# A decoder on one core: slot attention computed on transposed queries and keys, and the first weights of several stages issued a stage earlier

### What does this kernel compute?

```python
q = (hs @ Wq.T).reshape(B, T, H, DK)          # H = 16, DK = DV = 128
k = (hs @ Wk.T).reshape(B, T, H, DK)
q = _rope(q, cos, sin).transpose(0, 2, 1, 3)
k = _rope(k, cos, sin).transpose(0, 2, 1, 3)
v = (hs @ Wv.T).reshape(B, T, H, DV).transpose(0, 2, 1, 3)
s = hs @ Ws1.T @ Ws2.T + bs2                  # M = 64 slots
s = jnp.clip(s, -CLAMP, CLAMP).reshape(B, T, H, M).transpose(0, 2, 1, 3)
z = jax.lax.cumlogsumexp(s, axis=2)
es = jnp.exp(s)
enz = jnp.exp(-z)
mask = jnp.tril(jnp.ones((T, T), dtype=bool))
A = jnp.einsum('bhtd,bhjd->bhtj', q, k) * scale
A = jnp.where(mask, A, 0.0)
ok = enz * jnp.einsum('bhtj,bhjm->bhtm', A, es)
qv = jax.nn.softmax(ok, axis=-1)
W2 = jnp.einsum('bhtm,bhjm->bhtj', qv * enz, es)
W2 = jnp.where(mask, W2, 0.0)
o = jnp.einsum('bhtj,bhjd->bhtd', W2, v)
g = (hs @ Wg.T).reshape(B, T, H, DV)
o_n = o * jax.lax.rsqrt(jnp.mean(o * o, axis=-1, keepdims=True) + EPS) * g_norm_weight
o_g = o_n * (g * jax.nn.sigmoid(g))
return o_g.reshape(B, T, H * DV) @ Wo.T
```

### Which lines change?

A class `Ahead` holds buffers and loads of a later stage. The stage ahead allocates them on the other side of the on-chip memory and issues the loads behind (in `bit_ffn`: instead of) its own; the later stage waits for one semaphore where it first needs them. It is applied to l0s, l0f, l1f, l2f and l3x (their weights, for l0s and l3x the context too) and to the query weight alone of l1a and l2a. Tables, biases of other stages and the remaining weights of l1a and l2a are still loaded by their own stage. l1s, l3s, l2x and l3f are not loaded ahead.

```diff
     def __exit__(self, kind, value, trace):
         self.ctx.close()
+        if self.early:
+            self.early.ctx.close()
+            self.sems.append(self.early.loaded)
         if kind is None:
             self.nc.all_engine_barrier()
             self.nc.clear_and_free_semaphores(self.sems)
...
+class Ahead:
+    def __init__(self, core, name, side):
+        self.nc, self.name, self.side, self.ctx = core.nc, name, side, ExitStack()
+        self.loaded = core.nc.alloc_semaphore(f"{name}_loaded_ahead")
+        self.tensors, self.loads = {}, []
+        core.ahead[name] = self
+    def add(self, name, shape, src):
+        self.tensors[name] = self.ctx.enter_context(self.nc.sbuf_tensor(f"{self.name}_{name}", shape, F32, side=self.side))
+        self.loads.append((self.tensors[name], src))
+    def issue(self):
+        for dst, src in self.loads:
+            self.nc.sync.dma_start(dst[:], src).then_inc(self.loaded, 16)
+    def wait(self, engine):
+        engine.wait_ge(self.loaded, 16 * len(self.loads))
...
+def small_head_ahead(core, layer, side):
+    ahead, name = Ahead(core, f"l{layer}s", side), f"l{layer}s"
+    for n in ("wq", "wk", "wv"):
+        ahead.add(n, [P, DC, D], chunked(core.dram[f"{name}_{n}"], D))
+    ahead.add("ctxT", [P, DC, TOK], chunked(core.dram["ctxT"], TOK))
+    return ahead
...
+def bit_ffn_ahead(core, layer, side):
+    ahead, name, dram = Ahead(core, f"l{layer}f", side), f"l{layer}f", core.dram
+    ahead.add("lanes", [16, D * 1024 // 16], dram[f"{name}_lanes"])
+    ahead.add("w1", [P, DC, 2048], chunked(dram[f"{name}_w1"], 2048))
+    ahead.add("w2", [P, 8, D], chunked(dram[f"{name}_w2"], D))
+    if layer == 1:
+        ahead.add("had", [P, DC, D], chunked(dram["hadamard"], D))
+    else:
+        ahead.add("w_norm", [P, D], dram["L0_ffn_w_norm"].partition_broadcast(P))
+    return ahead
...
+def query_weight_ahead(core, name, src, side):
+    ahead = Ahead(core, name, side)
+    ahead.add("wq", [P, DC, 2048], chunked(core.dram[src], 2048))
+    return ahead
...
                 sp.dma_start(wk_rope[:], chunked(dram["l0a_wk_rope"], H * ROT)).then_inc(k_rope_loaded, 16)
                 sp.dma_start(wv_up_T[:], chunked(dram["l0a_wv_up_T"], LAT)).then_inc(value_loaded, 16)
                 sp.dma_start(wo[:], chunked(dram["L0_attn_Wo"], D)).then_inc(value_loaded, 16)
+                following.issue()
...
             @block.scalar
             def _(act):
...
+                early.wait(act)
                 nc.scalar.activation(lanes[:], lanes[:], ACT.Abs, accum_out=part[:LANES, by_lanes, 0:1]).then_inc(lanes_summed, 1)
...
             @block.vector
             def _(dve):
-                dve.wait_ge(loaded, 16 * len(loads))
...
             def _(dve):
-                dve.wait_ge(loaded, 16 * len(loads))
+                early.wait(dve)
...
```

```diff
+        def turns(engine, turn):
+            for i in range(-2, 1):
+                turn(i, i % 2, i)
+            with engine.Fori(0, 6) as n:
+                turn(2 * n + 1, 1, None)
+                turn(2 * n + 2, 0, None)
+            for i in range(13, TILES + 1):
+                turn(i, i % 2, i)
+        def has(at, ahead):
+            return at is None or 0 <= at + ahead < TILES
...
+                def project_turned(out, weight, g, x):
+                    for h in range(HG):
+                        cols = slice((g * HG + h) * HD, (g * HG + h + 1) * HD)
                         for c in range(DC):
+                            last = nc.tensor.matmul(out[:, h * P:(h + 1) * P], weight[:, c, cols], x[:, c, :],
                                                     start=c == 0, stop=c == DC - 1)
                     return last
...
+                def turn(i, parity, at):
+                    x_front, x_mid = xT[1 - parity], xT[parity]
+                    if has(at, 0):
+                        pe.wait_ge(q_ready, i + 1)
+                        pe.wait_ge(k_ready, i + 1)
+                        if has(at, -1):
+                            pe.wait_ge(gate_ready, G * i - 1)
+                        for h in range(H):
+                            for seq in HALVES:
+                                last = nc.tensor.matmul(area_d[seq, h * SEQ:(h + 1) * SEQ], kT[:, h, seq], qT[:, h, seq],
+                                                        start=True, stop=True)
                         last.then_inc(a_made, 1)
+                        if has(at, -1):
+                            pe.wait_ge(gate_ready, G * i)
+                        pe.wait_ge(es_ready, i + 1)
+                        turn_pairs(area_c, es).then_inc(esT_made, 1)
+                    if has(at, 1):
+                        pe.wait_ge(xT_ready, i + 2)
+                        if at == -1:
+                            early.wait(pe)
+                        if has(at, 0):
+                            pe.wait_ge(v_ready, G * i + G)
+                        project_turned(area_a, wq, 0, x_front).then_inc(q_made, 1)
+                        if at == -1:
+                            pe.wait_ge(tables_loaded, 16 * len(tables))
+                            pe.wait_ge(ones_set, 1)
+                        if has(at, 0):
+                            pe.wait_ge(esT_ready, i + 1)
+                            pe.wait_ge(a_ready, i + 1)
+                        for c in range(DC):
+                            last = nc.tensor.matmul(s1_psum, ws1[:, c, :], x_front[:, c, :], start=c == 0, stop=c == DC - 1)
+                        last.then_inc(s1_made, 1)
+                    if has(at, 0):
+                        if not has(at, 1):
+                            pe.wait_ge(a_ready, i + 1)
+                        for h in range(H):
+                            for seq in HALVES:
+                                last = nc.tensor.matmul(area_d[seq, h * M:(h + 1) * M], a[seq, h, :], es[seq, h, :],
+                                                        start=True, stop=True)
                         last.then_inc(slots_made, 1)
+                    if has(at, 1):
+                        if has(at, 0):
+                            pe.wait_ge(enz_ready, i + 1)
+                        project_turned(area_b, wq, 1, x_front).then_inc(q_made, 1)
+                        pe.wait_ge(s1_ready, i + 2)
+                        for b in range(2):
+                            last = nc.tensor.matmul(area_c[:, b * BANK:(b + 1) * BANK], s1T[:], ws2[:, b * BANK:(b + 1) * BANK],
                                                     start=True, stop=True)
                         last.then_inc(s_made, 1)
+                        if at == -1:
+                            pe.wait_ge(wk_loaded, 16)
+                        pe.wait_ge(q_swapped, G * i + G + 1)
+                        project_turned(area_a, wk, 0, x_front).then_inc(k_made, 1)
+                    if has(at, -1):
+                        if has(at, 0):
+                            pe.wait_ge(shifted, i + 1)
+                            pe.wait_ge(esT_ready, i + 1)
+                        if has(at, 1):
+                            pe.wait_ge(clamped, i + 2)
                         for g in range(G):
+                            pe.wait_ge(o_gated, G * i - G + g + 1)
+                            for n in range(HG):
+                                last = nc.tensor.transpose(of_oT[g][:, n * P:(n + 1) * P], o[:, g * HG + n, :], core.ident[:])
+                            last.then_inc(oT_made, 1)
+                    if has(at, 1):
+                        pe.wait_ge(q_swapped, G * i + 2 * G)
+                        project_turned(area_b, wk, 1, x_front).then_inc(k_made, 1)
+                        pe.wait_ge(k_swapped, G * i + G + 1)
+                    if has(at, 0):
+                        pe.wait_ge(fill_ready, i + 1)
+                        if has(at, -1):
+                            pe.wait_ge(oT_ready, G * i)
+                        turn_pairs(area_c, slots).then_inc(fillT_made, 1)
+                    if has(at, -1):
+                        pe.wait_ge(oT_ready, G * i)
+                        output(range(0, HG - 1))
+                    if has(at, 0):
+                        pe.wait_ge(esT_ready, i + 1)
+                        pe.wait_ge(fillT_ready, i + 1)
+                    if has(at, -1):
+                        output(range(HG - 1, HG))
+                    if has(at, 0):
+                        for n in range(NP):
+                            for odd, seq in ((0, 0), (1, 1), (0, 1), (1, 0)):
+                                rows, cols = HALVES[odd], HALVES[seq]
+                                last = nc.tensor.matmul(area_d[cols, odd * BANK + n * SEQ:odd * BANK + (n + 1) * SEQ],
+                                                        esT[rows, n, cols], fillT[rows, n, cols], start=True, stop=True)
+                        last.then_inc(w_made, 1)
+                    if has(at, 1):
+                        pe.wait_ge(k_swapped, G * i + 2 * G)
+                        pe.wait_ge(es_ready, i + 2)
```

(164 more changed lines are left out.)

529 lines of the change are left out of this document (168 added, 361 removed).

### What does the profiler show before the change?

How to read it: one execution, slowest core, us unless ns; L and a number is a source line. 1 busy time by engine, 2 the same in 40 slices (tenths; PEclk the granted TensorE clock), 3 DMA queues, 4 the chain that set the end, 5 groups by cost and what they waited for, 6 DMA issues and landing times. The chain is left out here.

```text
span 5527.2 us, 75382 instructions
## 1 busy us (share of the span) xinstructions
PE 4368.6 (79%) x27362; PEld 2746.5 (50%) x27362; DVE 3499.7 (63%) x5797; ACT 2128.4 (39%) x3545; POOL 662.1 (12%) x731
## 2 busy tenths in 40 slices
PE   8967634799999976545699986775588888799998
PEld 5645511466666655433588874453222222355554
DVE  6957767566666646578676664466889889622222
ACT  5645432232333222222244431232588888611110
POOL 3420000222223221000000001001000000000000
PEclk9988855999999988777799998997655555599999
DMA  1000010200000000100100000000388888600000
GB/s 55 0 22 0 0 31 0 79 0 0 0 0 0 0 29 0 33 0 0 63 1 0 0 1 28 8 0 27 68 158 161 159 158 161 132 12 23 11 23 15
DMA packets 575721, 201.47 MB, mean 36 GB/s; under 512 B 540881, under 2 KB 567377, under 8 KB 572514
## 3 DMA queue, kind: packets, MB, share of 16 engines
q1 hardware_dynamic: 575618, 200.10, 16.7%
HBM read 63.74 MB, written 2.10 MB: 12 GB/s over the span
## 5 line engine op out<-in xcount | busy, mean ns | idle before, releaser
L2635 ACT ACTIVATE l3x_e<-psum,l3x_bias,l3x_ps_now 128x512 int16<-128x512 f32 (+1 forms) x768 | 697.9, 916 | 144.7 <-DVE l3x_bias L2714 140.7
L2580 PE MATMUL psum<-l3x_kT,l3x_q_now 64*128 64x512 bf16 x1024 | 527.0, 616 | 166.3 <-ACT l3x_e L2635 143.2
L2708 DVE TENSOR_REDUCE l3x_top<-psum 128x1 f32<-128x512 f32 (+1 forms) x768 | 619.1, 862 | 27.6 <-PE psum L2580 25.8
L2580 PEld LDWEIGHTS psum<-l3x_kT,l3x_q_now 64*128 64x128 bf16 x1024 | 85.6, 105 | 458.6 <-ACT l3x_e L2635 413.1
L2908 DVE TENSOR_TENSOR l3f_h<-psum,l3f_sg 128x512 f32<-128x512 f32 x128 | 88.5, 692 | 352.1 <-PE psum L2801 351.9
L2841 ACT ACTIVATE l3f_sg<-psum 128x512 f32<-128x512 f32 x128 | 76.5, 598 | 561.9 <-PE psum L2801 561.9
L2801 PE MATMUL psum<-l3f_xT,l3f_gate_w 128*128 128x512 f32 x512 | 242.6, 596 | 2.4 <-DVE l3f_h L2908 1.7
L2801 PE MATMUL psum<-l3f_xT,l3f_up_w 128*128 128x512 f32 x512 | 241.2, 593 | 0.0
L2813 PE MATMUL psum<-l3f_down_w,l3f_h 128*128 128x256 f32 x1024 | 225.6, 379 | 0.0
L2813 PEld LDWEIGHTS psum<-l3f_down_w,l3f_h 128*128 128x128 f32 x1024 | 194.6, 190 | 38.4 <-issue 13.4
L2588 PEld LDWEIGHTS psum<-l3x_v_int,l3x_pT 128*128 128x128 f16 x4096 | 129.3, 105 | 155.5 <-issue 147.5
(11 more groups left out here) (611 smaller groups left out, 9634.4 us busy)
## 6 DMA issues: line engine op xcount, KB each, us to landing
l3x_pT<-l3x_e SPq DMA_TRANSPOSE x256, 4.3
l3f_gate_w<-in_l3f_gate SPq DMA_DIRECT2D x8, 512.0 KB, 3.6
l3f_up_w<-in_l3f_up SPq DMA_DIRECT2D x8, 512.0 KB, 4.4
l3f_down_w<-in_l3f_down SPq DMA_DIRECT2D x8, 512.0 KB, 5.6
X<-in_x SPq DMA_DIRECT2D x1, 2048.0 KB, 8.4
l0a_wo<-in_L_attn_Wo SPq DMA_DIRECT2D x1, 2048.0 KB, 12.4
l0s_ctxT<-in_ctxT SPq DMA_DIRECT2D x1, 2048.0 KB, 10.9
l0f_w<-in_l0f_w SPq DMA_DIRECT2D x1, 2048.0 KB, 16.5
```

What stands on the lines that cost most here:

```text
L2580: last = nc.tensor.matmul(place(h, part)[:, b * BANK:(b + 1) * BANK], q_now[rows, h, :], kT[rows, h // 2, (first + b) * BANK:(first + b + ...
L2635: nc.scalar.activation(e[:, h % E_BUFS, keys(part)], place(h, part), ACT.Exp, bias=bias[:, h:h + 1], scale=ps_now[:, h:h + 1], accum_out=t ...
L2708: nc.vector.tensor_reduce(top3[:, h, g:g + 1], place(h, part), X_AXIS, ALU.max)
```

### How fast was the old version?

| what | us |
|---|---|
| measured time, median of 3 | 5533.56 |
| profiled execution, its own time / span | 5528.96 / 5527.2 |
| PE, DVE, ACT, POOL busy in the span | 4368.6, 3499.7, 2128.4, 662.1 |
| slot attention, from its first load to the next stage's | 974.81 to 2048.54 |
| l0s: first load issued, xc copied | 371.25, 383.59 |
| l0f: first load, lanes read by ACT | 690.94, 703.15 |
| l1a: first load, xc copied | 974.81, 988.44 |
| l1f: first load, lanes read by ACT | 2316.73, 2328.90 |
| l2a: first load, xT taken, first projection | 2690.17, 2691.37, 2697.91 |
| l2f: first load, first transpose | 3408.70, 3417.56 |
| l3x: first load, xc copied | 3774.62, 3790.09 |

### What happened to the run time?

Run time went down by 4.5%.

The changed kernel takes 5289.01 us (median; 5284.42 to 5293.83) against 5536.07 us for the kernel before beside it: ratio 0.9552, 95% interval [0.9535, 0.9569], 247 us less. Forecast were 5325 us, between 5270 and 5385.

A forecast was written before the change was run, and what follows sets the result against it. TensorE was taken to set the time of the slot attention. That stage was to give about 147 us and the early loads 63: 5533 - 147 - 63 = 5323 us, 5325 as likeliest, between 5270 and 5385.

The forecast's parts named there:

- TensorE sets the time of the stage: Slot attention: TensorE, busy 999 of 1074 us, sets the time, so TensorE work that goes there shortens the kernel.
- 43 of 56 us a tile: Slot attention: VectorE takes over GpSimd's additions, about 5 us a tile, lands near this and stays below TensorE.
- The chain through VectorE and ScalarE: Slot attention: TensorE waits at every hand-over, some 14 us a tile more, kernel 5550 us; slower given chance 0.02.
- TensorE's work: Slot attention: TensorE work saved, summed over its parts, 9.5 us a tile, 152 us in all.
- Key scores: Slot attention: in blocks of 64 they cost 2.2 us a tile instead of 4.1, so 1.9 less.
- the slot product: Slot attention: also cut to blocks of 64, should save as much as key scores, an estimate of 1.7 us a tile.
- Read-back and values: Slot attention: values and read-back together give perhaps 0.6 us a tile.
- The query projection: Slot attention: queries stay about level when projected in transposed form.
- The step on the key projection: Slot attention: projecting keys in transposed form costs 7.4 us a tile instead of 8.5, so 1.1 less.
- The term for waits: Slot attention: 10 us taken back for waits in VectorE's chain and for filling a deeper pipeline.
- The 5 for the earlier start: Slot attention: 5 us gained because this stage starts earlier.
- The early loads: Heads of l0s, l0f, l1f, l2a, l2f and l3x: loads issued early end the waits there, 63 us.

### Why the range held, and what was mis-sized

**Main cause.** The kernel became 247 us faster (5536.07 to 5289.01), and most of that is TensorE work that the slot attention no longer does. With the rebuilt stage alone the kernel took 5350.03 us, 182 less than the 5532.35 beside it; with the early loads alone 5480.08, 52 less. In the traces the stage went from 1073.7 to 893.1 us. TensorE's busy time gives 148.2 of those 180.6 us (some 20 of them are a clock that no longer falls, see below), its idle time the other 32.4.

**That TensorE sets the time of the stage was right.** When transposes were put back into the changed kernel and made TensorE busy 58.6 us longer in the stage, the stage took 58.2 us more (893.1 to 951.3) and the kernel 5353.14 us, 64 more. When VectorE got 36 us more work (668.9 to 704.5 us busy), the stage stayed at 893.1 us. VectorE had been put at 43 of 56 us a tile; it was busy 668.9 of 893.1 us, which is 41.8 of 55.8. The chain through VectorE and ScalarE, named as the strongest way to a slower kernel, did not set the time.

**TensorE's work: forecast 152 us, measured 148, but not from the parts as they were summed.** Gone are the transposes, 67.1 us. Key scores fell by 31.5 us (64.9 to 33.4; forecast 1.9 a tile, 30), the slot product by 27.2 (forecast 1.7 a tile, 27). Read-back and values together fell by 22.8, where 0.6 a tile, 10 us, was forecast: the read-back halved (36.9 to 18.6) and the values hardly moved (63.9 to 59.4). The query projection, taken as level, rose by 6.0 (117.2 to 123.2), and the key projection fell by 15.3 (136.2 to 120.9). These rows alone add up to 158 us less, and all rows of the stage to 162 (1048.5 to 886.9). But groups overlap in time, so rows add up to more than the busy time: by 49 us before (1048.5 against 999.3) and by 36 after (886.9 against 851.1). The forecast took every us of a row for a us of the stage. That it met 148 so closely, with too little for the read-back and nothing for this overlap, is in part luck. The Trainium skill, in TensorEngine Tiling (Array Packing), section When to Use Tiling, names a contraction of 64 and a stationary side of 64 as uses of separate tiles of the array, with a factor of 2 for each. The trace agrees for the scores, whose stationary side became 64: 64.9 to 33.4 us.

**The step on the key projection was wrong in its cause.** It took 136.2/16 = 8.5 us a tile as the cost of the old form and 7.4, read from the rotary attention, as that of the new, 1.1 less. Measured were 7.6 and a gain of 15.3 us, 1.0 a tile, so the number held. But the value projection of the same shape took 116.5 us in the same stage. The 136.2 held a clock that had fallen, as one stretch of the kernel before shows:

```profile
core 0: us, PE busy (x) PEld busy (x) DVE busy (x) ACT busy (x) POOL busy (x), PEclk, DMA share, GB/s
1490.00:1495.00 5.00, 5.00 (x25) 3.26 (x24) 4.85 (x7) 0.63 (x1) 2.35 (x1) 1.00 0.00 0
1497.00:1499.00 2.00, 2.00 (x4) 0.97 (x4) 1.96 (x2) 0.38 (x1) 1.04 (x1) 0.50 0.00 0
1501.00:1503.00 2.00, 2.00 (x3) 0.68 (x2) 0.00 (x0) 0.00 (x0) 0.00 (x0) 0.50 0.00 0
1506.00:1510.00 4.00, 3.70 (x8) 1.44 (x8) 3.85 (x6) 0.48 (x1) 2.35 (x1) 1.00 0.00 0
```

```profile
1496.98 6.71 PE L1941 MATMUL psum<-l1a_wk,l1a_xT 128*128 128x512 f32 x8
```

The granted clock is 1.00 until 1495, 0.50 (1.2 GHz) from 1497 to 1503, and 1.00 again (2.4 GHz); TensorE had been busy without a break ahead of the fall, but had idled in the stretch ahead of that (8.4 of 10 us busy from 1470 to 1480). The eight records of the key projection under it took 6.71 us where the same eight take 3.70 in the next turn. In stretches of 65 us the granted clock of the old stage was 0.95 to 0.97 in 10 of the 15 between 1000 and 1975 us, which sums to 0.32 x 65 = 21 us; the rebuilt stage ran at 1.00 from 1000 to 1795 us. So some 20 of the 148 us are clock and not work, an estimate from these rows, and 19.7 of them (136.2 - 116.5) lay in the key projection. At full clock the turned form costs more: 123.2 against 117.2 us for queries, 120.9 against about 116.5 for keys. The forecast named the granted clock of 0.97 but had no term for it, and the clock covered for the wrong sign of this step: that its number held is luck.

**The term for waits was the large miss.** The prediction took back 10 us for waits and a deeper pipeline and added 5 for the earlier start, a net loss of 5; TensorE's idle time in fact fell by 32.4 us. The 5 for the earlier start was right: with its query weight loaded by the stage itself the new stage took 897.2 us, and 893.1 with the early load. The 10 us for waits had the wrong sign. The table of waits of the kernel before had it: 20.7 us for the output, 14.9 for the sine products, 7.5 for the layernorm, each a little in every turn, 43.1 together, and the changed order puts other TensorE work over each; about 16 us of other waits, most of them single ones, came in. That the first was a real cost is shown by a run: with GpSimd's weighting of the second group of gates left out of the kernel before, its stage took 16.6 us less and this wait fell to 3.0 us. That the sine wait went because the additions left GpSimd is excluded: with only these moved to VectorE the wait was 16.2 us against 14.9 and the kernel took 5531.07 us against 5530.03. That the waits went by the new order is the reading of the two traces and wasn't tried by itself. With idle time and work together the stage gave 181 us and not 147.

**The early loads: forecast 63 us, measured 52 alone.** The heads gave what the table promised, 63 us in the sum of six stages (forecast 12, 12, 12, 6, 8.5 and 13; measured 11.2, 11.3, 12.2, 5.8, 5.6 and 16.8). l3x was 16.8 us shorter, of which its head is 13.6. In the changed kernel three stages that issue loads were 5.6 us longer together, but this is not shown to be a cost of the loads: one of them, l3s, lasted 219.2 and 219.5 us in two kernels without early loads, against 218.3 in the changed one and 216.2 in the kernel before. The share that the DMA engines were busy in the stages ahead was 0.02 to 0.10 and not 0.03 to 0.07, and it was right as a sign that nothing large would collide.

### What carries over to other kernels?

Where one engine is busy over 90% of a stage, add two things: the busy time that the change removes from it, and the small waits of every turn in its table of waits, which a new order may cover; here the second was worth 32 of 181 us. Rows of groups that overlap add up to more than the busy time, so check their sum against it. Before a row is taken as the cost of a shape, set it against another row of the same shape in the same stage, since a fallen clock hides in busy time. Loads issued a stage early gave about the heads of the stages here, 52 us in the kernel with these loads alone, for heads of 63.

### What did the runs show of the hardware that I had not expected?

**The clock falls inside a stage that is 96% busy.** Between 1200 and 1800 us the old stage had TensorE busy 574 of 600 us, and yet its granted clock fell to 0.50 in most turns. With the gates taken directly, or the additions moved to VectorE, the old order still had stretches at 0.95 to 0.97, and its key projection took 134.9 and 137.4 us; the rebuilt stage stayed at 1.00 even with the transposes put back. The Trainium skill, in TensorE: Matmul & The Clock Gate, section A second HAM failure mode: psum-queue depth-cycling, tells of a kernel in which frequent short idling between groups of matmuls made the clock swing between half and full. The trace agrees so far that the stage with three waits in every turn has the falls and the one without them has none; the two differ in much else. With the gates taken directly, one of the three waits was gone and the falls stayed. Which of the old order's gaps brings the fall, or whether one does, is open.

**Blocks of 64 gave between a fourteenth and a half.** The slot product fell from 60.5 to 33.3 us, the read-back from 36.9 to 18.6, the values only from 63.9 to 59.4. Busy time in us per record in the changed stage: 33.3 us / 1024 = 0.033 for the slot product (64 columns, two blocks by turns), 59.4 / 1024 = 0.058 for the values (128 columns, two blocks by turns), and 18.6 / 1024 = 0.018 for the read-back, which has 64 columns like the slot product but goes round four pairs of row half and column half. The values, twice as many records of the same streamed width as before, were cut to a quarter of the array and gained 7%. Streamed width and order of the blocks differ at once here, and no run changed one of them alone.

**VectorE slows beside GpSimd.** The output's scaling by the norm (L2387), two inputs in on-chip memory, took 4.18 us for two while GpSimd weighted gates, as the timelines of the changed kernel show:

```profile
1412.25 4.18 DVE L2387 TENSOR_TENSOR l1a_o<-l1a_o,l1a_rstd 128x1024 f32<-128x1024 f32 x2
```

```profile
1411.87 2.35 POOL L2269 TENSOR_TENSOR l1a_gate<-l1a_gate,l1a_gnorm 128x1024 f32<-128x1024 f32 x1 [1.08 <-ACT l1a_gate L2214]
```

With two additions of VectorE put ahead of it, the same scaling came behind GpSimd's operation and took 2.35 us for two, while the additions beside GpSimd took 4.11:

```profile
1408.40 2.34 POOL L2270 TENSOR_TENSOR l1a_gate<-l1a_gate,l1a_gnorm 128x1024 f32<-128x1024 f32 x1 [1.02 <-ACT l1a_gate L2215]
1409.02 4.11 DVE L2386 TENSOR_TENSOR l1a_spare<-l1a_k_sin 128x1024 f32<-128x1024 f32 x2
1413.04 2.35 DVE L2391 TENSOR_TENSOR l1a_o<-l1a_o,l1a_rstd 128x1024 f32<-128x1024 f32 x2
```

The Trainium skill, in SBUF — State Buffer, section SBUF: two separate sides, says that a VectorE operation with two inputs there and a GpSimd operation that reads there exclude each other; the trace agrees with it. Here it cost nothing that shows: the stage took 893.1 us in both kernels.
